# A recommendation tower: gathers in four rows of 7 with stops at the grams, groups of 3, 3, 4 and 4

**Profile.** One profiled execution on the slowest core, in us unless ns is written; L12 is line 12 of the kernel. 1 busy time (PEld: TensorE's weight loads), 2 busy tenths in 40 slices (PEclk: granted clock), 3 DMA queues, 4 the chain that ended last, 5 costly groups with the idle time before them and its releaser, 6 DMA issues.

```text
span 412.8 us, 14516 instructions
## 1 busy us (share of the span) xinstructions
PE 358.2 (87%) x6416; PEld 334.1 (81%) x6416; DVE 278.7 (68%) x190; ACT 159.8 (39%) x271; POOL 219.9 (53%) x228
## 2 busy tenths in 40 slices
PE   0887668997989999899998989999997989998836
PEld 0776557997879998899798988899797989997635
DVE  3999698972659657992797467973799186932200
ACT  2365342343333454334432363334523353346302
POOL 5778424665247663666356664666365754665000
PEclk9999968998889999999998999999999999999969
DMA  7999113311133113311223123311332123211000
GB/s 187 271 288 287 28 30 101 92 46 50 39 97 90 44 46 100 95 45 45 81 79 74 45 53 103 92 45 45 101 85 54 43 59 98 59 45 50 15 18 2
DMA packets 22607, 33.30 MB, mean 81 GB/s; under 512 B 6111, under 2 KB 14943, under 8 KB 22587
## 3 DMA queue, kind: packets, MB, share of 16 engines
q1 hardware_dynamic: 15234, 18.26, 15.4%
q0 software_dynamic: 7168, 14.69, 14.0%
q10 hardware_dynamic: 186, 0.09, 0.1%
HBM read 29.93 MB, written 0.01 MB: 73 GB/s over the span
## 4 chain that ended last, share of the span: by engine, by line
PE 54%; DMA 14%; issue 11%; POOL 10%; DVE 8%; ACT 2%; SPq 1%; POOLq 0%; ACTq 0%; DVEq 0%
PE psum L478 25%; DMA rows<-table,idx 11%; POOL rows L272 10%; PE psum L504 9%; PE psum L561 7%; DVE onehot L297 5%; PE psum L493 4%; PE psum L517 3%; PE psum L518 3%; PE psum L519 2%; DVE hot_lo L284 2%; ACT feats L356 1%; DMA lows<-table 1%; PE psum L569 1%; SPq L183 1%
## 5 line engine op out<-in xcount | busy, mean ns | idle before, releaser
L272 POOL DMA_INDIRECT rows<-table,idx x224 | 219.7, 981 | 159.0 <-issue 63.6
L297 DVE TENSOR_TENSOR onehot<-ids_b,psum 125x2048 fp32r<-125x2048 int16 x96 | 214.9, 2283 | 15.1 <-PE psum L478 9.2
L356 ACT ACTIVATE feats<-psum 128x512 f32<-128x512 f32 (+2 forms) x120 | 81.3, 709 | 137.8 <-PE psum L478 118.5
L478 PE MATMUL psum<-onehot,hot_hi 125*128 125x256 f32 x768 | 113.7, 292 | 18.8 <-ACT hot_hi L356 10.0
L478 PEld LDWEIGHTS psum<-onehot,hot_hi 125*128 125x128 f32 x768 | 100.7, 195 | 24.6 <-issue 15.0
L478 PE MATMUL psum<-onehot,hot_lo 125*128 125x256 f32 x768 | 109.5, 286 | 0.0
L478 PEld LDWEIGHTS psum<-onehot,hot_lo 125*128 125x128 f32 x768 | 100.3, 194 | 1.2
L280 DVE COPY gram<-psum 26x416 f32<-26x416 f32 x64 | 37.4, 584 | 86.7 <-PE psum L504 81.8
L504 PEld LDWEIGHTS psum<-feats 128*26 128x26 f32 x4096 | 42.5, 104 | 19.1 <-issue 14.4
L504 PE MATMUL psum<-feats 128*26 128x26 f32 x4096 | 47.6, 193 | 11.9 <-issue 8.8
L493 PE MATMUL psum<-ident_sb,rows 128*128 128x128 f32 x240 | 37.1, 287 | 12.3 <-DMA rows<-table,idx 5.9
(11 more groups left out here) (24 smaller groups left out, 119.3 us busy)
## 6 DMA issues: line engine op xcount, KB each, us to landing
lows<-table SPq DMA_DIRECT2D x12, 448.0 KB
ids_b<-hot_ids SPq DMA_DIRECT2D x8, 512.0 KB, 3.7
rows<-table,idx POOLq DMA_INDIRECT x224, 2.6
ids_b<-hot_ids SPq DMA_DIRECT2D x8, 256.0 KB, 3.7
rows<-dense SPq DMA_DIRECT2D x16, 64.0 KB, 3.4
lows<-w SPq DMA_DIRECT2D x1, 1024.0 KB, 23.9
lows<-table SPq DMA_DIRECT2D x12, 52.0 KB
pairs<-gram SPq DMA_DIRECT2D x16, 39.0 KB
```

The source lines that it names most:

```text
L272: pool.indirect_dma_start(out=rows[:, f, :], out_offset=None, in_=tables[f - 1], in_offset=bass.IndirectOffsetOnAxis(ap=idx[:, 2 * s + t, ...
L297: nc.vector.tensor_tensor(onehot[f % SLOTS][0:HP_ROWS, :, :], ids_b[0:HP_ROWS, f:f + 1, :].to_broadcast([HP_ROWS, HC, SB]), psum[0:HP_ROWS ...
L356: return nc.scalar.activation(o, x, ACT.Copy)
L478: mm = nc.tensor.matmul(psum[:, bank, m * SB:(m + 1) * SB], part[0:HP_ROWS, f, c, :], onehot[f % SLOTS][0:HP_ROWS, c, :], start=(part is h ...
```

**Timings so far.**

| what | value |
|---|---|
| time, median of 3 runs | 413.4 us (412.19 to 414.82) |
| the profiled execution's own time, and its span | 414.65 us, 412.8 us |
| TensorE matmuls busy (PE) | 358.2 us, 87% |
| VectorE busy (DVE) | 278.7 us, 68% |
| ScalarE busy (ACT) | 159.8 us, 39% |
| GpSimd busy (POOL) | 219.9 us, 53% |
| mean granted TensorE clock | 0.963 |
| shares of the chain that ended last | PE 54%, DMA 14%, issue 11%, POOL 10%, DVE 8% |

**Task.**

```python
e = jnp.stack([tbl_0[ids[:, 0]], ..., tbl_25[ids[:, 25]]], axis=1)
combined = jnp.concatenate([dense_features[:, None, :], e], axis=1)      # 2048 x 27 x 128
interactions = jnp.einsum('bfd,bgd->bfg', combined, combined)
z = interactions[:, iu, ju]                                              # the 351 pairs above the diagonal
h = jnp.concatenate([z, r_dense_features], axis=1)                       # 2048 x 479
h = jnp.maximum(h @ W_top1 + b_top1, 0.0)                                # 479 x 512
h = jnp.maximum(h @ W_top2 + b_top2, 0.0)                                # 512 x 256
y = h @ W_top3                                                           # 256 x 1
```

**Modification.** The groups get 3, 3, 4 and 4 gathers (the first holds the dense rows too) in place of 3, 4, 4 and 3. One semaphore counts all gathers of a group. GpSimd's waits for the group before go; in their place it waits, in each turn, for gram 1 of the turn before ahead of tile 0's second group, for all gathers of tile 0's third group ahead of its fourth, for all gathers of tile 1's first group ahead of its second, and for gram 0 ahead of tile 1's fourth group. The waits for a free group stay.

```diff
-    GROUPS = [list(range(g, min(g + 4, NR))) for g in range(0, NR, 4)]
+    ENDS = (0, 4, 7, 11, NR)
+    GROUPS = [list(range(a, b)) for a, b in zip(ENDS, ENDS[1:])]
...
-    gathered_last = [[sem(f"gathered_last{t}_{g}") for g in range(NG)] for t in range(2)]
...
-        def wait_gathered(eng, s, t, g):
-
-            eng.wait_ge(gathered[t][g], 16 * (sum(f > 0 for f in GROUPS[g]) - 1) * (s + 1))
-
...
             def wait_landed(s, t, g):
 
-                if g > 0:
-                    wait_gathered(pool, s, t, g - 1)
-                elif t == 0:
-                    wait_gathered(pool, s - 1, 1, NG - 1)
+                pool.wait_ge(gathered[t][g], 16 * sum(f > 0 for f in GROUPS[g]) * (s + 1))
+
+            def wait_gram(s, t):
+
+                pool.wait_ge(gram_done[1], 2 * s + t + 1)
...
                         wait_rows_free(pool, s, t, g)
-                        if s > 0:
-                            wait_landed(s, t, g)
-                        if s > 0 and t == 0 and g == 1:
-
-                            pool.wait_ge(gram_done[1], 2 * s)
+                        if s > 0 and (t, g) == (0, 1):
+                            wait_gram(s - 1, 1)
+                        elif s > 0 and (t, g) == (0, 3):
+                            wait_landed(s, 0, 2)
+                        elif s > 0 and (t, g) == (1, 1):
+                            wait_landed(s, 1, 0)
+                        elif (t, g) == (1, 3):
+                            wait_gram(s, 0)
...
-                                ).then_inc((gathered_last if f == features[-1] else gathered)[t][g], 16)
+                                ).then_inc(gathered[t][g], 16)
...
-                copy(feats[:, t, :, 4 * g:4 * g + w],
+                copy(feats[:, t, :, GROUPS[g][0]:GROUPS[g][0] + w],
...
-                wait_gathered(pe, s, t, g)
-                pe.wait_ge(gathered_last[t][g], 16 * (s + 1))
+                pe.wait_ge(gathered[t][g], 16 * sum(f > 0 for f in GROUPS[g]) * (s + 1))
```

**Estimate beforehand.** Two nearly level chains, GpSimd's gathers and TensorE's fixed order of work, were taken to bound the kernel. About 3 us in the first turn, 3 us in three and 0 to 1 us in four made 413.4 + 12 = 425 us, range 414 to 435.

**After the run.** Run time went up by 6.0%.

| | before | after |
|---|---|---|
| time, median of 10 runs each, same chip | 413.75 us | 438.33 us |
| ratio, 95% interval | | 1.0599 (1.0559 to 1.0639) |
| the profiled execution's own time, and its span | 414.65 us, 412.8 us | 440.07 us, 438.0 us |
| mean granted TensorE clock | 0.963 | 0.934 |

A forecast was written before the change was run, and what follows sets the result against it.

The forecast's parts named there:

- 11.6 us were forecast: Whole kernel: about 12 us added to 413.4 us by later second grams, giving 425 us.
- the rows of seven gathers and the two full stops of GpSimd: GpSimd's gathers: little change up to the first gram; a full stop costs about 2 us, two replace five of some 0.8 us.
- the stop at gram 0 lies on the path: Tile 1's last four gathers start after the first gram; TensorE has only about 4 us of work in between.
- The size of that wait: From the first gram's end to landed rows: 0.8 + 3.7 + 2.6 = 7.1 us.
- GpSimd's restart (0.8 us): GpSimd, after the first gram: it restarts 0.8 us after that gram ends.
- the three spacings from one gather's start to the next (3.75 us): Tile 1's last four gathers: each follows the one before after 1.25 us, three spacings counted as 3.7 us.
- The landing: Last gather of tile 1: its rows have landed 2.6 us after its start.
- The sum: Later second grams over the turns: 12 us in all, 413.4 + 12 = 425 us.
- The forecast's 2.8%: Whole kernel: the predicted slowdown from 413.4 to 425 us, about 12 us.
- The terms of the sum: Turns: about 3 us in the first, 3 us in each of three TensorE set, 0 to 1 us in four others.

**Why the time rose by 24.6 us where 11.6 us were forecast.**

The main cause of the 24.6 us is the stop of GpSimd at gram 0, with four gathers behind it. Without that stop and with all else of the change in place the kernel took 409.9 us, 0.4% less than the kernel before timed beside it; with the stop it is 6.0% slower. About 2.65 points of the 6.0 are the clock of TensorE, which falls behind the wait that the stop makes: with that wait filled by idle matmuls the kernel was 3.3% slower. The other 3.3 points are mostly the wait itself.

Each step of the forecast:

- That the rows of seven gathers and the two full stops of GpSimd (waits for all gathers of a group) change little: right. They stay in the kernel of 409.9 us.
- That the stop at gram 0 lies on the path, since the last four gathers now start behind gram 0 and TensorE has only about 4 us of work until it needs them: right. TensorE's transposes had waited 5.9 us for gathers in the whole run and waited 26.7 us after the change.
- The size of that wait: somewhat too small. 7.1 us from the gram's end to landed rows were forecast, 7.85 us were measured in one turn from the gram's end to the start of the transposes. GpSimd's restart (0.8 us) and the three spacings from one gather's start to the next (3.75 us) were as counted. The landing was not: 2.6 us were counted and 3.1 to 3.4 us measured in the six last turns, where the last gather starts 1 us behind the start of the gram's move into the pairs. In the kernel with three gathers behind the stop the last one starts just ahead of that move, and its rows were used 2.66 us after its start. The kernel before had such landings already, off the path: a gather at 198.08, 1.05 us behind the start of a move, took 3.4 us. That the move slows the landing is read from this order and not shown: no run took the move away, and in the first turn after the change a gather 0.95 us behind the move's start landed in 2.65 us.
- What the wait does to TensorE behind it: missing from the forecast, and this is the step that failed. The sum counted the wait alone and took layer 2 behind it at its old length. After the change TensorE stood 3.5 to 3.8 us in each of the six last turns, and the granted clock was then 0.59 to 0.76 over layer 2 (part of it at 1.2 GHz instead of 2.4 GHz), which took 4.6 to 5.9 us instead of 3.46 us: 9.5 us in six turns. The Trainium skill, on the page TensorE: Matmul & The Clock Gate, section "HAM oscillation — how this bites in real kernels", describes a loop whose wait for data sends TensorE to 1.2 GHz in every pass, so that each pass starts slow; the trace here agrees, with one slow stretch in each of these turns. With the wait filled by 24 idle transposes the clock stayed at 1.00 over layer 2 in these turns, and the kernel took 425.2 us, 3.3% above the kernel before.

So the parts, as ratios to the kernel before: the stop with three gathers behind it and the rest of the change, 1.4%; the fourth gather's longer wait, 3.34 - 1.41 = 1.9%; the clock, 5.99 - 3.34 = 2.65%, 10.9 us. The two differences are good to about 0.7 points each, since each of the ratios has an interval of 0.4 to 0.5 points to either side.

The forecast's 2.8% was an account of the wait alone, and the kernel with the wait filled, 3.3% above the kernel before, agrees with it in size. That is in part luck. The terms of the sum (3 us in the first turn, 3 us in each of three turns, 0 to 1 us in four others) add up to 12 to 16 us, and the forecast took the lowest. The loss also fell elsewhere. With the wait filled, the first two turns lost 4.0 us (layer 2 of the second turn starts at 111.46 instead of 107.45) and the six others 0.9 us each on average (layer 2 starts 46.5 us apart, 45.7 us before). These 9.2 us are less than 3.3% (13.7 us), as the two profiled executions are only 8.0 us apart: 422.7 us, the fastest of its kernel, and 414.65 us.

Not settled is a part of the loss in the first two turns, where layer 2 of the second starts at 113.54 after the change and at 107.45 before. The chain of waits through the end of the first turn (start us, length us, what), before,

```profile
60.00 2.98 PE psum L504 x202
62.98 1.96 issue
...
65.29 9.27 PE psum L478 x64
```

and after:

```profile
59.89 2.65 DMA rows<-table,idx
...
64.45 1.66 PE psum L502 x118
...
67.76 3.72 issue
...
71.83 6.39 PE psum L477 x32
```

The second turn's hot lookups (L478, L477) start at 71.83 instead of 65.29, so the delay is there when the first turn ends. The second gram (L504, L502) starts 4.45 us later, behind a wait of 4.66 us for gathers. The other 2.1 us lie in that gram, with a pause of 3.72 us where 1.96 us stood before; the cause of the longer pause is open. With three gathers behind the stop and the other stops in place, layer 2 of the second turn starts at 107.29; but the kernel before ran a part of its second turn at the lower clock (0.76 from 104.80 to 107.45), so single executions don't tell what the size of the last group does there.

**What to carry to other kernels.**

When a wait is put in front of an engine, count what follows it as well. After a change, look at the granted clock of the stretch behind each new wait on TensorE, not only at the wait. A stop that seems free because the next group is short can cost several times as much when one more transfer is put behind it: with three gathers behind this stop the changed kernel was 1.4% slower than the kernel before, with four 6.0%. Where such a wait can't be removed, harmless matmuls that fill it can be worth their place (here 6.0% became 3.3%), and they are a good experiment to tell the wait from the clock.

**What the runs showed of the hardware.**

A wait of 3.5 to 3.8 us on TensorE in each turn was followed each time by a stretch at the lower clock; waits of 1.5 to 1.8 us in the same place, in the two kernels with three gathers behind the stop, were followed by layer 2 at 3.46 us. With 24 transposes of the identity in the longer wait, whose output nobody reads, the granted clock was 1.00 over layer 2 in the six last turns.

In the six last turns after the change, the gather that started 1 us after the gram's move had begun landed 3.1 to 3.4 us after its start; the three gathers before it took 2.45 to 2.65 us, one of them 2.83 us. In the first turn the one that started 0.95 us after that move landed in 2.65 us.
